# A graph layer on one core: one gathered tile of eighty becomes columns copied from node states turned in SBUF, with a new order on TensorE and the tail chunk in the middle

## The chip, the core and the metric

The kernel runs on one core of one Trainium2 chip. The metric is the device time of one launch in microseconds. A core has TensorE (PE, its weight loads PEld), VectorE (DVE), ScalarE (ACT), GpSimd (POOL) and SyncE (SP), each with its own instruction stream, and 16 DMA engines that SP, ACT and POOL give work to. TensorE reads SBUF and writes PSUM.

## What is computed

There are 12500 nodes with 64 features and 212500 edges, sorted by their destination node; every edge has 64 features of its own.

```python
h = maximum(layernorm(x), 0)                       # 12500 x 64
msg = relu(concat([h[src], edge_x], 1) @ W_pre + b_pre)   # 212500 x 128
z = segment_sum(msg, dst) / maximum(deg, 1)        # deg: edges of a node
out = x + (relu(z @ W_up + b_up) + h)              # where deg > 0, else x + h
```

All of it is in fp32.

## The kernel before

**Prologue.** The node features are loaded into the tile `nodes` (128 partitions x 98 rows of 64), normalized by ScalarE and VectorE in four pieces, and stored to the DRAM table `h_table` (lines 325 to 330). Each gather of h afterwards reads that table. The first ten chunks gather x instead and are normalized after the gather.

**Edges.** 512 edges are a chunk: four tiles of 128 edges, `comb[k]` with 128 partitions x 4 x 128, the first 64 columns the sources' h, the other 64 the edge's own features. There are 415 chunks and a tail of 20 edges. The first 15 chunks are written out; then 20 loop bodies of 20 chunks follow (`SC = 20`), the first of them unrolled, the rest in hardware loops in two halves with a block in the middle (`MIDDLE`) that counts edges outside their windows, for a slow path that these inputs don't take. A ring of ten `comb` buffers lies between the loaders and the compute: what fills chunk n's buffer waits until chunk n - 10 has been turned.

**Loading, three queues at once.**
- POOL: `gather_body` (line 476), one indirect DMA per tile (line 462), 128 rows of 256 bytes each. Four per chunk, but three in chunks 3, 10 and 17 of a body (`ROW_U`).
- The fourth tile of those three chunks comes as 128 single rows: SP issues 52 of them, ACT 76 (`fetch_rows`, line 271; `load_offsets`, line 265, puts up to 28 addresses at once into registers; ACT's loop is `fetch_tile`, line 568). Their addresses were worked out before the loop (`row_off`) and stored to a small DRAM table, from which SP loads `row_at`.
- SP also loads each chunk's edge features (line 289), indices, the node rows for the output, and stores the results.

**Compute of chunk n.** TensorE turns the four tiles (`turn`, line 625). VectorE copies the result from PSUM to `comb_t` (`evacuate`, line 876). TensorE multiplies by `w_pre` (`multiply`, line 631). VectorE takes the maximum with -b_pre, which is the message less its bias (`message`, line 882), and makes a one-hot matrix of each edge's place in a window of 64 nodes (`one_hot`, line 869). TensorE sums the messages per node as a product with the one-hot (`sum_window`, line 641). VectorE adds the window to the accumulator `acc`, the number of edges too (`add_window`: reduction line 892, additions lines 895 and 897; line 886 first loads the window's base into a register). TensorE's order in a body is turn n, products of n - 1, sums of n - 2; VectorE's is one-hot n, evacuation n, message n - 1, additions of n - 2.

**Output.** Twice a body 300 finished nodes are copied from `acc` (`stage`, line 918), projected by `w_up` on TensorE (`project`, lines 649 and 650), and finished on VectorE (`finish` and `project_done`, lines 903 to 922). Behind the loop the last chunks are drained, the tail of 20 edges runs through the same steps (lines 705 to 713, 995 to 1004), ACT stages the last 500 nodes (line 555), and they are projected and stored.

## Time and profile before

| | |
|---|---|
| median of 3 runs | 2037.03 us (2035.95 to 2037.93) |
| the profiled execution | 2036.56 us, span 2034.8 us |
| TensorE clock granted, mean | 0.795 of full speed |
| loop bodies | 20, of which 19 with row fetches |
| DMA | 129.78 MB, mean 64 GB/s |

Busy time in this profile leaves out register, branch, semaphore and DMA-issuing instructions; those of an engine's sequencer carry a q behind the engine's name (ACTq). "issue" is time in which an engine waited for nothing that the profile shows. A timeline row has the start and the duration in us, the engine, the line, the operation, and in brackets how long the engine had been idle and what ended that.

### The profile page before, as it was taken

How to read it: one execution, taken by the hardware profiler on the slowest of the kernel's cores; microseconds unless marked ns; L12 is line 12 of the kernel's file. 1: busy time of each engine (PE TensorE's matmuls, PEld its weight loads, DVE VectorE, ACT ScalarE, POOL GpSimd, SP SyncE). 2: the span in 40 equal slices, each digit the busy share in tenths (PEclk: the TensorE clock that was granted, in tenths of full speed). 3: DMA queues.
4: the chain of work that ended last, by engine and by line, in shares of the span. 5: the costliest groups of instructions: out<-in, count | busy, mean ns of one | idle time of the engine just before them, and what ended most of it. 6: DMA issues, size and time to landing. Idle time of an engine off the chain costs nothing.

```text
span 2034.8 us, 46744 instructions
## 1 busy us (share of the span) xinstructions
PE 1365.5 (67%) x8994; PEld 1318.9 (65%) x8994; DVE 1209.5 (59%) x2992; ACT 57.7 (3%) x107; POOL 1523.9 (75%) x1612
## 2 busy tenths in 40 slices
PE   1876666766676676766657576767767766766676
PEld 0866666666676676666656576667766766666665
DVE  7855555555556565655666565555555656565565
ACT  6500000000000000000000000000000000000000
POOL 7777777777777777777777777777777777777775
PEclk9878888777868777778878877787787778787778
DMA  6422232323222222223223322232323222222321
GB/s 182 96 57 59 59 63 59 62 57 66 62 61 60 61 60 61 59 61 60 60 58 63 62 62 62 59 62 59 67 59 62 60 61 60 62 62 60 62 56 28
DMA packets 381003, 129.78 MB, mean 64 GB/s; under 512 B 353526, under 2 KB 353869, under 8 KB 380601
## 3 DMA queue, kind: packets, MB, share of 16 engines
q1 hardware_dynamic: 320692, 73.29, 17.2%
q0 software_dynamic: 51328, 52.63, 12.2%
q14 instruction: 305, 2.50, 0.4%
q10 hardware_dynamic: 8664, 1.13, 0.3%
q8 instruction: 14, 0.23, 0.1%
HBM read 120.45 MB, written 6.43 MB: 62 GB/s over the span
## 4 chain that ended last, share of the span: by engine, by line
POOL 65%; issue 22%; DMA 6%; PE 4%; DVE 2%; POOLq 1%; ACT 1%; DVEq 0%; SPq 0%; ACTq 0%
POOL comb L462 65%; DMA comb<-h_table,src_idx 6%; PE bank L625 2%; PE bank L631 1%; ACT nodes L527 1%; PE bank L641 1%; DVE stats L760 1%; POOLq L482 1%; POOLq L460 0%; PE bank L649 0%; PE bank L650 0%; DMA nodes<-in_x_dram 0%; DVE nodes L770 0%; DVE e_stats L760 0%; DVE acc L822 0%
## 5 line engine op out<-in xcount | busy, mean ns | idle before, releaser
L462 POOL DMA_INDIRECT comb<-h_table,src_idx x1543 | 1462.8, 948 | 470.9 <-issue 459.0
L625 PE MATMUL bank<-ident,comb 128*128 128x128 f32 x1660 | 335.2, 337 | 609.4 <-DMA comb<-h_table,src_idx 587.6
L625 PEld LDWEIGHTS bank<-ident,comb 128*128 128x128 f32 x1660 | 226.4, 173 | 651.5 <-issue 419.2
L631 PE MATMUL bank<-w_pre,comb_t 128*128 128x128 f32 x3320 | 601.8, 342 | 29.8 <-ACT comb_t L550 26.9
L631 PEld LDWEIGHTS bank<-w_pre,comb_t 128*128 128x128 f32 x3320 | 561.4, 255 | 32.7 <-issue 24.6
L876 DVE COPY comb_t<-bank 128x512 f32<-128x512 f32 x400 | 275.6, 689 | 460.3 <-PE bank L625 455.4
L641 PEld LDWEIGHTS bank<-onehot,msg 128*128 128x128 f32 x3320 | 534.6, 244 | 1.9 <-DVE msg L882 1.8
L641 PE MATMUL bank<-onehot,msg 128*128 128x64 f32 x3320 | 532.5, 317 | 1.4 <-DVE msg L882 1.4
L882 DVE TENSOR_TENSOR msg<-bank,b_neg 128x512 f32<-128x512 f32 x415 | 286.0, 689 | 199.3 <-PE bank L631 194.9
L892 DVE TENSOR_REDUCE deg_win<-onehot 128x64 f32<-128x256 f32 x415 | 244.0, 588 | 51.8 <-issue 12.1
L869 DVE TENSOR_TENSOR onehot<-bank,rel_cols 128x256 f32<-128x256 f32 x415 | 172.9, 417 | 52.5 <-issue 52.5
L895 DVE TENSOR_TENSOR acc<-acc,bank 128x64 f32 x415 | 88.7, 214 | 28.7 <-PE bank L641 26.2
L897 DVE TENSOR_TENSOR acc<-acc,deg_win 128x64 f32 x415 | 94.7, 228 | 4.4
L584 ACT ACTIVATE comb_t<-bank 128x20 f32<-128x20 f32 x1 | 0.2, 188 | 1927.3 <-PE bank L705 1927.3
L649 PE MATMUL bank<-w_up,sums 128*75 128x65 f32 x324 | 52.6, 258 | 2.7 <-ACT sums L555 2.7
L650 PE MATMUL bank<-b_last,sums 128*75 128x65 f32 x324 | 52.0, 256 | 0.0
L462 POOL DMA_INDIRECT comb<-in_x_dram,first_idx x40 | 39.9, 997 | 13.9 <-issue 11.9
L649 PEld LDWEIGHTS bank<-w_up,sums 128*75 128x75 f32 x324 | 41.7, 174 | 2.8 <-issue 2.8
L650 PEld LDWEIGHTS bank<-b_last,sums 128*75 128x75 f32 x324 | 41.4, 173 | 0.0
L462 POOL DMA_INDIRECT comb<-h_table,first_idx x20 | 19.3, 964 | 7.6 <-issue 5.8
L527 ACT ACTIVATE nodes<-nodes,shift,rstd 128x64 f32<-128x64 f32 x68 | 23.0, 425 | 3.3 <-DVE shift L790 3.3
L517 ACT ACTIVATE acc<-zeros 128x2257 f32<-128x2257 f32 (+4 forms) x10 | 22.9, 2304 | 0.0
(101 smaller groups left out, 174.2 us busy)
## 6 DMA issues: line engine op xcount, KB each, us to landing
comb<-h_table ACTq DMA_DIRECT2D x4332, 0.2 KB
comb<-in_edge_attr_dram SPq DMA_DIRECT2D x415, 128.0 KB
comb<-h_table SPq DMA_DIRECT2D x2964, 0.2 KB
comb<-h_table,src_idx POOLq DMA_INDIRECT x1543
x_part<-in_x_dram SPq DMA_DIRECT2D x40, 75.0 KB
h_part<-h_table SPq DMA_DIRECT2D x40, 75.0 KB
out_dram<-res SPq DMA_DIRECT2D x40, 75.0 KB
nodes<-in_x_dram SPq DMA_DIRECT2D x3, 768.0 KB, 10.2
```

Of the source, the lines that this page charges most:

```text
L462: pool.indirect_dma_start(out=comb[k][:, j, 0:D], out_offset=None, in_=table[:, :], in_offset=bass.IndirectOffsetOnAxis(ap=index[:, j:j + ...
L625: last = pe.transpose(ps_t[k % 2][:, j * P:(j + 1) * P], comb[k][:, j, :], ident[:, :])
L631: last = pe.matmul(ps_m[k % 2][:, j * F:(j + 1) * F], comb_t[k % 2][:, j, :], w_pre[:, :], start=True, stop=True)
L641: last = pe.matmul(ps_w[k % 2][:, 0:WIN], msg[k % 2][:, j, :], onehot[k % U][:, j, :], start=(j == 0), stop=(j == J - 1))
L649: pe.matmul(o, own[:, 0, q, :], w_up[:, :], start=True, stop=False)
L650: last = pe.matmul(o, own[:, 1, q, :], b_last[:, :], start=False, stop=True)
L869: dve.tensor_tensor(onehot[k % U][:, :, :], ps_iota.unsqueeze(1).broadcast_to([P, J, WIN]), rel.unsqueeze(2).broadcast_to([P, J, WIN]), AL ...
L876: dve.tensor_copy(comb_t[k % 2][:, :, :], ps_t[k % 2][:, :].rearrange("p (j e) -> p j e", j=J)).then_inc(evacuated, 1)
L882: dve.tensor_tensor(msg[k % 2][:, :, :], ps_m[k % 2][:, :].rearrange("p (j f) -> p j f", j=J), b_neg[:, :].unsqueeze(1).broadcast_to([P, J ...
L892: dve.tensor_reduce(deg_win[:, :], onehot[k % U][:, :, :].rearrange("p j w -> p w j"), AX.X, ALU.add).then_inc(deg_summed, 1)
L895: dve.tensor_tensor(z, z, ps_w[k % 2][:, 0:WIN], ALU.add).then_inc(added, 1)
L897: dve.tensor_tensor(deg, deg, deg_win[:, :], ALU.add).then_inc(deg_added, 1)
```

## The change

One more tile of eighty is taken from POOL: the fourth tile of chunk 18 (`COL_U`) in bodies 1 to 19.

- After `h_table` is stored, TensorE turns `nodes` in place during body 0, two rows of nodes at a time: 49 transposes into a PSUM bank in 13 groups, each copied back by ACT (`turn_nodes`). Each node's h is then a half column (64 partitions) of one of 6272 columns.
- VectorE works out for each source of those tiles its column and its half (`columns_of_sources`, 13 small operations in a row between the first 15 chunks and body 0); SP stores both as DRAM tables behind body 0, and waits for the landing.
- In each body SP loads the tile's 128 column numbers and, to all partitions, its 128 halves. In chunks 2 to 17 VectorE loads 8 column numbers into registers per chunk and copies 8 columns of 128 x 1 from `nodes` to the tile `col`. In chunk 18 one operation keeps the right half of each column (`choose_half`), and TensorE multiplies it by `w_pre`'s first half, set twice (`multiply_cols`).
- TensorE's order becomes turn n, sums of n - 1, products of n; VectorE's becomes one-hot n, evacuation n, additions of n - 1, message n, copies.
- The tail chunk runs in the block in the middle; its gather stands in front of the loop. The last 500 nodes are projected straight from `acc`, 400 before the last chunk's sums and 100 behind them, for which the lowest window base of the last two chunks is raised to node 12400. `row_src` moves into a part of `acc` that is not yet in use.

The diff, cut to its core:

```diff
+    COL_U = (18,)
+    COL_AT = (range(2, 18),)
+    COL_AHEAD = (7,)
+    COL_TILES, COL_LOAD = len(COL_U), 8
+    COL_PART = P // len(COL_AT[0])
...
+    MP, MORE, LAST = 100, (4, 1), 2
+    MORE0 = [LOOP_FIN * FIN, N - MORE[1] * MP]
...
+        PAIRS_OF_ROWS = (NK + 1) // 2
+        TURNS = -(-PAIRS_OF_ROWS // 4)
+        TURN_AT = [*range(0, U + 1), *range(U + 4, 3 * U + 1)]
+        assert len(TURN_AT) == TURNS
+        assert PAIRS_OF_ROWS * 2 == NK + 1 and 2 * D == P
+        node_cols = nodes[:, :, :].rearrange("p k f -> p (k f)")
...
-        row_src = sb("row_src", [BODIES, ROW_TILES, CHUNK], i32)
+        row_src = acc[0:BODIES, 1, ZERO_PAST:ZERO_PAST + (ROW_TILES + COL_TILES) * CHUNK].bitcast(i32).rearrange(
+            "i (r e) -> i r e", r=ROW_TILES + COL_TILES)
...
+        col, col_h, col_half = ([sb(f"{name}{c}", [P, P]) for c in range(COL_TILES)] for name in ("col", "col_h", "col_half"))
+        col_at, w_twice = [sb(f"col_at{c}", [1, P], i32) for c in range(COL_TILES)], sb("w_twice", [P, F])
+        col_off, own_half = sb("col_off", [BODIES, COL_TILES * P], i32), sb("own_half", [P, 1])
...
+            def load_cols_at(i, c):
+                if not isinstance(i, int) or i > 1:
+                    sp.wait_ge(col_h_made[c], i - 1)
+                    sp.sem_inc(sp_rows_begun, 1)
+                own = slice(c * P, (c + 1) * P)
+                sp.dma_start(col_at[c][:, :], col_table[bass.ds(i, 1), own]).then_inc(col_at_in[c], 16)
+                sp.dma_start(col_half[c][:, :], half_table[bass.ds(i, 1), own].broadcast_to([P, P])).then_inc(col_at_in[c], 16)
...
+                        if u in COL_AHEAD and not first:
+                            load_cols_at(i, COL_AHEAD.index(u))
...
+            sp.wait_ge(col_off_made, 2)
+            sp.dma_start(col_table[:, :], col_off[:, :]).then_inc(col_table_stored, 16)
+            sp.dma_start(half_table[:, :], src_h).then_inc(col_table_stored, 16)
             sp.wait_ge(row_table_stored, 16)
+            sp.wait_ge(col_table_stored, 32)
             load_body(1)
...
+            pool.wait_ge(tail_in, 16 * 4)
+            pool.indirect_dma_start(
+                out=tail_comb[:, 0:D], out_offset=None, in_=h_table[:, :],
+                in_offset=bass.IndirectOffsetOnAxis(ap=tail_src[:, 0:1], axis=0),
+                bounds_check=None).then_inc(tail_h_in, 16)
...
-                               ROW_J if with_rows and u in ROW_U else J)
+                               ROW_J if with_rows and u in ROW_U + COL_U else J)
...
+            for d in (0, D):
+                act.activation(w_twice[d:d + D, :], w_pre[0:D, :], ACT.Copy).then_inc(w_twice_made, 1)
+            for t in range(TURNS):
+                act.wait_ge(nodes_turned, t + 1)
+                first, past = 4 * t * P, min(4 * (t + 1), PAIRS_OF_ROWS) * P
+                act.activation(node_cols[:, first:past], ps_n[:, 0:past - first], ACT.Copy).then_inc(nodes_swapped, 1)
...
+            def multiply_cols(n, k, c, uses):
+                pe.wait_ge(evacuated, n + 1)
+                for j in range(J - 1):
+                    pe.matmul(ps_m[k % 2][:, j * F:(j + 1) * F], comb_t[k % 2][:, j, :], w_pre[:, :], start=True, stop=True)
+                o = ps_m[k % 2][:, ROW_J * F:J * F]
+                pe.matmul(o, comb_t[k % 2][D:F, ROW_J, :], w_pre[D:F, :], start=True, stop=False)
+                pe.wait_ge(col_h_made[c], uses)
+                pe.matmul(o, col_h[c][:, :], w_twice[:, :], start=False, stop=True).then_inc(multiplied, 1)
+            def turn_nodes(t):
+                pe.wait_ge(nodes_swapped, t) if t else pe.wait_ge(h_stored, 16 * (len(PIECES) + 1))
+                for q in range(4 * t, min(4 * (t + 1), PAIRS_OF_ROWS)):
+                    last = pe.transpose(ps_n[:, q % 4 * P:(q % 4 + 1) * P], node_cols[:, q * P:(q + 1) * P], ident[:, :])
+                last.then_inc(nodes_turned, 1)
...
-                if n == 1:
+                if n >= 1:
+                    sum_window(n - 1, n - 1)
+                else:
                     pe.wait_ge(rel_cols_done, 4)
                     pe.wait_ge(weights_in, 16 * 4)
-                if n >= 1:
-                    multiply(n - 1, n - 1)
-                if n >= 2:
-                    sum_window(n - 2, n - 2)
+                multiply(n, n)
...
-                    multiply(n - 1, k - 1)
-                    sum_window(n - 2, k - 2)
-                    if u % (2 * U) == U + 3:
+                    sum_window(n - 1, k - 1)
+                    if u in COL_U and not first:
+                        multiply_cols(n, k, COL_U.index(u), i)
+                    else:
+                        multiply(n, k)
+                    if first and u in TURN_AT:
+                        if u == TURN_AT[0]:
+                            pe.wait_ge(bias_made, 1)
+                        if u == U + 4:
+                            pe.wait_ge(upd_made, 1)
+                        turn_nodes(TURN_AT.index(u))
+                    if u % (2 * U) == U + 1:
+                        if first:
+                            pe.wait_ge(nodes_swapped, sum(t < u for t in TURN_AT))
                         pe.wait_ge(staged, SB // 2 * i + (u // (2 * U) + 1))
-                        project(FP, FS)
+                        project(groups_of_sums(sums, FP, FS), FP, FS)
...
+            pe.transpose(ps_tail_t, tail_comb[:, :], ident[0:TAIL, 0:TAIL]).then_inc(tail_turned, 1)
+            pe.wait_ge(tail_evacuated, 1)
+            pe.matmul(ps_tail_m, tail_comb_t[:, :], w_pre[:, :], start=True, stop=True).then_inc(tail_multiplied, 1)
+            pe.wait_ge(tail_msg_ready, 1)
+            pe.matmul(ps_tail_w, tail_msg[:, :], tail_onehot[:, :], start=True, stop=True).then_inc(tail_summed, 1)
+            pe.wait_ge(tail_added, 2)
...
+            pe.wait_ge(added, CHUNKS - LAST)
+            pe.wait_ge(deg_added, CHUNKS - LAST)
+            pe.wait_ge(upd_made, LOOP_FIN)
+            project(sums_of(MORE0[0], MP, MORE[0]), MP, MORE[0], more_ps[0])
             sum_window(CHUNKS - 1, CHUNKS - 1)
-            pe.wait_ge(msg_ready, DONE)
-            pe.wait_ge(added, CHUNKS - 1)
-            pe.matmul(ps_w[CHUNKS % 2][:, 0:WIN], msg[CHUNKS % 2][0:TAIL, 0, :], tail_onehot[:, :], start=True, stop=True
-                      ).then_inc(summed, 1)
-
-            pe.wait_ge(upd_made, LOOP_FIN)
-            for e in range(EXTRA):
-                pe.wait_ge(staged, LOOP_FIN + e + 1)
-                project(NP, 2, more_sums[e], more_ps[e])
+            pe.wait_ge(added, CHUNKS)
+            pe.wait_ge(deg_added, CHUNKS)
+            project(sums_of(MORE0[1], MP, MORE[1]), MP, MORE[1], more_ps[1])
...
+            def load_places(i, u, part):
+                for c, at in enumerate(COL_AT):
+                    if u in at:
+                        if u == at[0] and part == 0:
+                            dve.wait_ge(col_at_in[c], 32 * i)
+                            dve.sem_inc(cols_begun, 1)
+                        first = COL_PART * (u - at[0]) + COL_LOAD * part
+                        places = nc.values_load_multi_w_load_instructions(
+                            col_at[c][0:1, first:first + COL_LOAD], engines=[mybir.EngineType.DVE], min_val=0,
+                            max_val=PAIRS_OF_ROWS * P - 1, skip_runtime_bounds_check_because="the sources are nodes")[1]
+                        return [(c, e, place) for e, place in zip(range(first, first + COL_LOAD), places)]
+                return []
+            def copy_columns(columns):
+                for c, e, place in columns:
+                    copied = dve.tensor_copy(col[c][:, e:e + 1], node_cols[:, bass.ds(place, 1)])
+                    if e == P - 1:
+                        copied.then_inc(cols_copied[c], 1)
+            def choose_half(i, c):
+                dve.wait_ge(cols_copied[c], i)
+                dve.scalar_tensor_tensor(out=col_h[c][:, :], in0=col_half[c][:, :], scalar=own_half[:, 0:1], in1=col[c][:, :],
+                                         op0=ALU.is_equal, op1=ALU.mult).then_inc(col_h_made[c], 1)
...
+                with_cols = not isinstance(i, int)
                 for u in range(SC):
                     n, k = SC * i + (FIRST + u), FIRST + u
                     one_hot(n, k)
+                    if with_cols and u in COL_U:
+                        choose_half(i, COL_U.index(u))
+                    if u % (2 * U) == U + 3:
+                        finish(2 * i + u // (2 * U), u // (2 * U), i + 1)
+                    if u % (2 * U) == U + 1:
+                        stage(2 * i + u // (2 * U), n - 1)
                     evacuate(n, k)
-                    if u % (2 * U) == U + 2:
-                        stage(2 * i + u // (2 * U), n - 2)
-                    message(n - 1, k - 1)
-                    add_window(n - 2, k - 2)
-                    if u % (2 * U) == U + 4:
-                        finish(2 * i + u // (2 * U), u // (2 * U), i + 1)
+                    columns = load_places(i, u, 0) if with_cols else []
+                    add_window(n - 1, k - 1)
+                    message(n, k)
+                    for part in range(1, COL_PART // COL_LOAD if with_cols else 0):
+                        columns += load_places(i, u, part)
+                    copy_columns(columns)
...
+            columns_of_sources()
             body(0)
+            dve.wait_ge(nodes_swapped, TURNS)
```

## Rows read from the trace of the kernel before

**Rows 1.** Page, part 1, busy time and share of each engine
```profile
PE 1365.5 (67%) x8994; PEld 1318.9 (65%) x8994; DVE 1209.5 (59%) x2992; ACT 57.7 (3%) x107; POOL 1523.9 (75%) x1612
```

**Rows 2.** Page, part 4, chain that ended last
```profile
POOL 65%; issue 22%; DMA 6%; PE 4%; DVE 2%; POOLq 1%; ACT 1%; DVEq 0%; SPq 0%; ACTq 0%
```

**Rows 3.** Windows of POOL alone: start:end, length, POOL busy (count), clock, DMA share, GB/s
```profile
82.70:182.70 100.00, 75.64 (x80) 0.81 0.31 65
200.00:2000.00 1800.00, 1361.54 (x1437) 0.79 0.29 61
```

**Rows 4.** Waits of POOL: us in total, times, longest
```profile
POOL comb L462 <- PE bank L625: 11.9, 39, 0.3
```

**Rows 5.** Timeline of the last stretch: start, us, engine, line
```profile
2012.59 1.09 PE L625 MATMUL bank<-ident,comb 128*128 128x128 f32 x4 [2.60 <-DMA comb<-h_table,src_idx]
...
2015.12 0.95 POOL L462 DMA_INDIRECT comb<-h_table,src_idx  x1 [0.30 <-issue]
...
2017.62 0.63 PE L625 MATMUL bank<-ident,comb 128*128 128x128 f32 x4
...
2031.87 0.29 DVE L911 TENSOR_TENSOR more_res<-upd,more_xh 125x128 f32<-125x128 f32 x1
```

**Rows 6.** ACT's row fetches in the timeline, and register loads of line 266
```profile
1000.64 9.36 ACTq L274 DMA_DIRECT2D comb<-h_table  x28
...
L266 ACTq TENSOR_LOAD <-row_at x171: 1528/1909/2234, 154.9 to 1994.3; - x171
```

**Rows 7.** SP: its waits from 160 to 1990, and an edge load in its timeline
```profile
SPq L289 <- PE bank L625: 105.9, 94, 7.6
...
1043.83 0.55 SPq L289 DMA_DIRECT2D comb<-in_edge_attr_dram  x1
```

**Rows 8.** DVE: timeline in a backlog, timeline without one, register load, line 911's group
```profile
1075.97 0.59 DVE L892 TENSOR_REDUCE deg_win<-onehot 128x64 f32<-128x256 f32 x1
...
1076.70 0.22 DVE L897 TENSOR_TENSOR acc<-acc,deg_win 128x64 f32 x1
1076.84 0.42 DVE L869 TENSOR_TENSOR onehot<-bank,rel_cols 128x256 f32<-128x256 f32 x1
1077.18 0.68 DVE L876 COPY comb_t<-bank 128x512 f32<-128x512 f32 x1
1077.77 0.68 DVE L882 TENSOR_TENSOR msg<-bank,b_neg 128x512 f32<-128x512 f32 x1
1078.37 0.58 DVE L892 TENSOR_REDUCE deg_win<-onehot 128x64 f32<-128x256 f32 x1
...
1005.29 0.69 DVE L882 TENSOR_TENSOR msg<-bank,b_neg 128x512 f32<-128x512 f32 x1 [1.01 <-PE bank L631]
...
1006.10 0.60 DVE L892 TENSOR_REDUCE deg_win<-onehot 128x64 f32<-128x256 f32 x1
...
L886 DVEq TENSOR_LOAD <-base_ok x415: 299/305/548, 58.3 to 2023.9; - x139
...
L911 DVE TENSOR_TENSOR res<-upd,xh 75x256 f32<-75x256 f32 x40 | 16.8, 420 | 1.4
```

**Rows 9.** PE's products of two chunks in the timeline
```profile
1067.97 1.91 PE L631 MATMUL bank<-w_pre,comb_t 128*128 128x128 f32 x8
...
1071.18 1.06 PE L631 MATMUL bank<-w_pre,comb_t 128*128 128x128 f32 x8
```

**Rows 10.** DVE's waits for issue: us in total, times, longest
```profile
DVE onehot L869 <- issue: 52.5, 27, 3.4
...
DVE deg_win L892 <- issue: 12.1, 19, 1.6
```

**Rows 11.** POOL and DVE near one copy of line 918; an operation of one column
```profile
611.29 0.46 DVE L918 COPY sums<-acc 128x600 f32 x1
611.39 1.18 POOL L462 DMA_INDIRECT comb<-h_table,src_idx  x1 [0.30 <-issue]
...
L981 DVE TENSOR_SCALAR outside<-ext x1: 143/143/143, 1065.8 to 1065.8; 128x1 f32<-128x1 f32 x1
```

More of the change, by code:

```diff
@@ L66, in gnn_kernel @@
     assert len(SP_PARTS) == SC and all((U + u) % RING not in (U - 1, RING - 1) for u in ROW_U)
+    COL_U = (18,)
[3 more added lines that the diff above has]
+    COL_PART = P // len(COL_AT[0])
+    assert all(len(at) * COL_PART == P and at[-1] < u for at, u in zip(COL_AT, COL_U))
+    assert len({(U + u) % RING for u in ROW_U + COL_U} | {U - 1, RING - 1}) == ROW_TILES + COL_TILES + 2
     NK = N // P
@@ L231, in gnn_kernel @@
         idx_loads_begun, gathers_begun = sem("idx_loads_begun"), sem("gathers_begun")
+        col_off_made, col_table_stored = sem("col_off_made"), sem("col_table_stored")
+        col_at_in, cols_copied, col_h_made = ([sem(f"{name}{c}") for c in range(COL_TILES)]
+                                              for name in ("col_at_in", "cols_copied", "col_h_made"))
+        nodes_turned, nodes_swapped, w_twice_made = sem("nodes_turned"), sem("nodes_swapped"), sem("w_twice_made")
+        cols_begun = sem("cols_begun")
         turned, evacuated, multiplied = sem("turned"), sem("evacuated"), sem("multiplied")
@@ L422, in _ @@
             store_result(LOOP_FIN - 1, 1)
-            for e in range(EXTRA):
+            for e in range(2):
                 sp.wait_ge(more_ready, e + 1)
-                sp.dma_start(nodes_of(out, after_loop(e), NP), more_res[e][:, :, :]).then_inc(more_stored, 16)
+                sp.dma_start(nodes_of(out, MORE0[e], MP, MORE[e]), more_res[e][:, :, :]).then_inc(more_stored, 16)
             flag = sp.value_load(n_outside[0:1, 0:1], min_val=0, max_val=FLAG_MAX)
@@ L582, in _ @@
                     fetch_tile(i, r)
-            act.wait_ge(turned, DONE)
-            act.activation(comb_t[CHUNKS % 2][:, 0, 0:TAIL], ps_t[CHUNKS % 2][:, 0:TAIL], ACT.Copy).then_inc(evacuated, 1)
-            act.wait_ge(added, DONE)
-            act.wait_ge(deg_added, DONE)
-            act.wait_ge(projected, LOOP_FIN)
-            for e in range(EXTRA):
-                stage(after_loop(e), more_sums[e])
             flag = act.value_load(n_outside[0:1, 0:1], min_val=0, max_val=FLAG_MAX)
@@ L598, in _ @@
                     act.wait_ge(g_acc_done, 1)
-                    act.wait_ge(projected, b + (LOOP_FIN + EXTRA))
+                    act.wait_ge(projected, b + (LOOP_FIN + 2))
                     stage(b * 2 * NP)
@@ L651, in project, with sums_of @@
                 last.then_inc(projected, 1)
+            def sums_of(first, p, s):
+                return acc[:, :, first:first + s * p].rearrange("q c (s p) -> q c s p", s=s)
             for n in range(FIRST):
@@ L673, in body @@
                     uses = SC // RING * i + (k // RING + 1)
-                    rows = [r for r in range(ROW_TILES) if (ROW_U[r] - u) % RING == 0]
-                    if rows and (not isinstance(i, int) or i > 0):
-                        r = rows[0]
-                        tiles = (SC // RING * J - 1) * i + (J * (k // RING + 1) + (0 if u >= ROW_U[r] else 1))
-                        if u == ROW_U[r]:
+                    first = isinstance(i, int) and i == 0
+                    less = [v for v in ROW_U + COL_U if (v - u) % RING == 0]
+                    if less and not first:
+                        tiles = (SC // RING * J - 1) * i + (J * (k // RING + 1) + (0 if u >= less[0] else 1))
+                        if u in ROW_U:
+                            r = ROW_U.index(u)
                             pe.wait_ge(rows_by_sp[r], ROW_BY_SP * i)
@@ L984, in _ @@
             dve.tensor_copy(n_outside[:, :], n_outside_f[:, :]).then_inc(flag_ready, 1)
-            dve.wait_ge(more_in, 32 * EXTRA)
-            for e in range(EXTRA):
+            dve.wait_ge(more_in, 32 * 2)
+            for e in range(2):
                 dve.tensor_tensor(more_xh[e][:, :, :], more_x[e][:, :, :], more_h[e][:, :, :], ALU.add
                                   ).then_inc(more_xh_made, 1)
+            base = dve.value_load(base_ok[0:1, CHUNKS:CHUNKS + 1], min_val=0, max_val=N - 1)
@@ new lines, in _ @@
+            z, deg = acc[:, 0, bass.ds(base, WIN)], acc[0:TAIL, 1, bass.ds(base, WIN)]
+            dve.wait_ge(tail_turned, 1)
+            dve.tensor_copy(tail_comb_t[:, :], ps_tail_t).then_inc(tail_evacuated, 1)
+            dve.wait_ge(tail_multiplied, 1)
+            dve.tensor_tensor(tail_msg[:, :], ps_tail_m, b_neg[0:TAIL, :], ALU.max).then_inc(tail_msg_ready, 1)
+            dve.wait_ge(added, AT_MIDDLE - 1)
+            dve.wait_ge(deg_added, AT_MIDDLE - 1)
+            dve.wait_ge(tail_summed, 1)
```

132 lines of the change are left out of this document (71 added, 61 removed).

## The prediction

> **What bounds the kernel now.** I read the page's busy shares first [rows 1]: GpSimd is the busiest engine, TensorE and VectorE stand at 67 and 59%. The chain of waits [rows 2] then says what ends last: GpSimd's gathers on line 462 and the "issue" time between them make up most of it. The group and the window rows [rows 3] give the pace. 1437 gathers lie in 1800 us, so one starts every 1.253 us, of which 0.948 is its own time. GpSimd hardly waits for anyone: 11.9 us in all for TensorE [rows 4]. A loop body of 20 chunks is 80 tiles, of which 3 come as single rows from SP and ACT, so it has 77 gathers and lasts about 97 us. TensorE, VectorE and the row fetches only have to keep up, and have nine chunks of ring (some 40 us) to be late in.
>
> **What one gather fewer is worth.** Bodies 1 to 19 lose one gather each, 77 to 76: 19 x 1.253 = 23.8 us off GpSimd's line. The tail's gather moves from behind the last chunk to before the loop; there it stands in GpSimd's line and costs 1.25 us. Net -22.5 us.
>
> **The end.** The last chunk's last gather ends at 2016.07 and that chunk is turned at 2017.62 [rows 5]; from there to the end of the span it is 17.2 us now, with the tail chunk, two message-and-sum rounds and two projections of 250 nodes in it. After the change: turn and summing of the preceding chunk 2.5 us, its products 1.7 to 1.9 (the slow pace of [rows 5, 9]), then 400 nodes are projected (eight pairs of about 0.3, 2.4) while the message is made, the last sum 1.2, the additions 0.5, a projection of 100 nodes 0.6, VectorE's four small steps 1.0, and from the last result to the end 2.7 as now (2031.87 + 0.29 in [rows 5] to 2034.8). That is 13.5 us: -3.7, between -2.5 and -5.
>
> **The start.** Two small fills, one or two small steps on VectorE and one more load on SP stand ahead of the stored h table, which GpSimd waits for; at 0.14 us apiece, as the small operation of [rows 11], I put +0.5 (0 to 2).
>
> **What lies beside other work.** (a) Turning the 98 rows of nodes in SBUF: 49 transposes on TensorE and 13 copies on ACT in body 0. They delay chunks that have the ring's 40 us; what is late next is ACT's first row tile. ACT starts it at 154.9 now [rows 6]; it will have to wait for the 13th copy, in chunk 30, whose gathers end 16 chunks of 5.0 us behind 82.7 [rows 3], near 165: 10 to 15 us later. A tile costs ACT 31 us (below) of a ring of 43, so that room is used up once and grows back by about a microsecond a body: 0, at worst the 10 us. (b) The steps that split the sources into column and half, 13 small ones after the first 15 chunks, at 0.14 to 0.4 each: 2 to 5 us once on VectorE. (c) The tail chunk in the middle: seven operations one behind the other, by the short rows of [rows 8, 11] some 0.4 to 0.8 us each with their hand-overs, so 3 to 6 us once for TensorE and VectorE, and none for GpSimd. (d) The tables are stored behind body 0, and SP then waits for their landing, some 2 us with nothing urgent behind it: the edge loads queued there run nine chunks ahead. (e) TensorE's extra product in chunk 18, two matmul passes per body: 0.3 us, in its idle time.
>
> **The row fetchers.** ACT issues 28 rows in 9.36 us [rows 6], 0.334 each, and 9 register loads of 1.91 per body: 228 x 0.334 + 9 x 1.91 = 93.4 us. GpSimd's body will be 76 x 1.253 = 95.2. ACT's margin shrinks from 3.9 to 1.8 us. SP still waits 105.9 us for TensorE over 1830 us [rows 7], 5.6 per body; it loses 1.25 of that to the shorter body, and two more loads per body take some 0.55 each: 3 us are left. Neither becomes the bound by these rows, but ACT is the second closest.
>
> **VectorE is the closest.** In chunks 2 to 17 of each body it now loads 8 column numbers into registers and makes 8 copies of 128x1. The nearest rows: VectorE's load of one number takes 0.305 us (line 886 in [rows 8]), ACT's of 28 numbers 1.91 [rows 6]; in a straight line 8 take 0.7, the slower of the two sequencers may need 0.9, and I take 0.8 (ends 0.3 and 1.9). A copy with one register address: from the start of the addition at 1076.70 to the start of the one-hot at 1076.84 [rows 8] is 0.14 us, with a register operation for the address between them; so 8 x 0.14 = 1.1 (the 128x1 operation itself takes 0.143 [rows 11], which allows from 0.09 overlapped to 0.25 with more register work: 0.7 to 2.0).
>
> Now one backlogged chunk, start to start on VectorE. One-hot to evacuation 0.34. Evacuation to reduction: the load of the window's base takes 0.81 from an operation's start when nothing hides it (1005.29 to 1006.10 [rows 8]); behind the 8-number load, less what the sequencer runs ahead, 1.5. Reduction, two additions, to the message 0.87. Message to the first copy 0.60. Copies 1.14. Sum 4.45 us. The change's new order makes this also a circle with TensorE: evacuation, products of the same chunk, message, copies, one-hot, evacuation. With products at 1.06 us it is shorter than the sum above; at the lower clock they take 1.92 [rows 9], the message then waits until 2.7 us behind the evacuation instead of 2.4, and the chunk is 4.8. I take 4.6. The other four chunks take 2.4 backlogged now, 3.2 in the new order. A body: 16 x 4.6 + 4 x 3.2 + two finishes of 1.6 (three operations of 0.42, as line 911 in [rows 8], and two of 0.14 to 0.2) and two stagings of 0.46 [rows 11] + the choice of the half 0.3 + the waits for issue in front of one-hot and reduction, 64.6 us over 19 bodies [rows 10] = 3.4: 94.5 us, between 92 and 98. GpSimd's body is 95.2. So VectorE just keeps up, at 99%, where its spare time was over a third. It then cannot make up the 9 us that the middle already costs and the 5 of (b) and (c) within the loop, and some of that lag stands at the end: +4 (0 to 10).
>
> **Sum.** -22.5 - 3.7 + 0.5 + 4 = -21.7 us. The profiled execution took 2036.56 with a span of 2034.8; that makes 2014.9. The median of the runs shown is 0.5 higher, so 2015.3 against it; I say 2015.
>
> **A rule that speaks against it.** The copies read and write SBUF in fp32. A rival lies in what the 128x600 copy on line 918 does: it began at 611.29 and ran 0.46 us, and the gather that began at 611.39 took 1.18 us [rows 11], where the mean is 0.948. It delayed GpSimd until the copy had ended, and its length is worth 0.24 us of GpSimd's line. Whether a copy of a single column does so too, no row shows; it is rival 2. The Trainium skill's page "SBUF — State Buffer" (SBUF: two separate sides) has an fp32 copy within SBUF take the port pair that GpSimd needs for its descriptors, as an exclusive lock; by that, the trace agrees for the long copy, all 128 short ones of a body would be such holds. The Trainium skill's page "Advanced Engine Details and Errata" (VectorE Performance Modes) lets the two-port mode begin only where the outermost count is even, or odd and over one; by that the single-column copies would delay nobody.
>
> **Rivals.**
> 1. VectorE becomes the bound (the other side). The place is the circle in chunks 2 to 17; the price is 16 x 19 = 304 times whatever the chunk is longer than I think. Each 0.1 us more per chunk is 1.6 us a body and 30 us in all. Break-even against now is a body of 96.3, a chunk of 4.7. At a body of 98 the time is 2015 + 19 x 2.8 = 2068; at 97, 2049. For it: the sum is within 1% of the bound, a copy may need more than one register operation. Against it: in the backlog of [rows 8] VectorE's operations follow one another without a gap, and TensorE's products there are at the fast pace of [rows 9]. Chance 0.24.
> 2. The single-column copies hold GpSimd's port as line 918 does. If each is its own short hold of about 0.1 us, 128 of them meet a gather's start some 8 to 10 times a body at 0.05 each: 9 us, 2024. If a group of 8 holds it throughout its 1.14 us, 16 groups at about 0.5 make 8 us a body: 2170. Chance 0.06, mostly the former.
> 3. ACT becomes the bound: its 1.8 us of margin are less than the irregularity of its waits (it waits when the slot isn't free, and cannot make that up). Then the body goes to 95.7 to 96.5 and the time to 2022 to 2036. Chance 0.07.
> 4. The change does not do what it says: the windows' lower bound raised for the last two chunks could send the kernel through its slow path, or the copies could lie outside the loop. With 17 edges a node, chunk 413 starts at about node 12438, above 12400, so hardly: 0.01.
>
> **How the numbers follow.** My forecast, GpSimd still the bound, has 0.62 and 2008 to 2025. Rivals 1 and 3 in part still end faster. The range runs from 2008 (no lag, the better end) to 2060 (rival 1 up to a body of 97.5); outside lie rival 1's worse half, about 0.10, the port's worse case and a better end than I think. A measurement of this kernel can tell about 0.2%, 4 us, from no change: faster 0.70, within 0.04, slower 0.26.
>
> **What would show it.** Right: GpSimd has 1524 gathers from h in the loop with still 1.25 us from start to start and hardly any wait; a body of 95.2 us; copies 0.14 us apart in groups of 8; VectorE's wait for TensorE's turns nearly gone in chunks 2 to 17; 13 to 14 us from the last turn to the end. Wrong: GpSimd waits for TensorE's turns and its "issue" idle grows (rival 1: TensorE's products wait for the evacuation and no longer its turns for gathers); gathers beside the copies last over 1 us (rival 2); turns wait for ACT's rows (rival 3).

## The result, and the profile after

| | before | after |
|---|---|---|
| median | 2037.86 us (2035.95 to 2040.13, 14 runs) | 2032.75 us (2028.74 to 2035.92, 14 runs) |
| profiled execution | 2036.56, span 2034.8 | 2033.03, span 2031.2 |

The ratio is 0.9973 (95% interval 0.9965 to 0.9982): 5 us less, where 22 were forecast. The busy shares and the chain of waits of the page after:

```profile
PE 1488.8 (73%) x9085; PEld 1342.2 (66%) x9085; DVE 1347.4 (66%) x5462; ACT 65.3 (3%) x119; POOL 1504.6 (74%) x1593
...
ACTq 71%; issue 18%; PE 4%; DVE 3%; POOL 1%; ACT 1%; DVEq 1%; DMA 1%; SPq 0%; POOLq 0%
ACTq L313 56%; ACTq L305 15%; PE bank L686 2%; POOL comb L518 1%; PE bank L713 1%; ACT nodes L583 1%; DVE stats L849 1%; DVE msg L1025 0%; PE bank L680 0%; DVEq L1029 0%; DVE col L998 0%; DMA nodes<-in_x_dram 0%; DVE comb_t L1019 0%; DMA comb<-h_table 0%; DVEq L990 0%
```

The busy shares answer to [rows 1] and changed little. The chain is another one altogether: GpSimd led it with 65% [rows 2] and now has 1%; ScalarE's sequencer has 71%, with the single-row DMAs of `fetch_rows` (line 313 after) and their register loads (line 305). In the busy shares ScalarE stands at 3%, as instructions that issue DMAs aren't counted there.

**GpSimd did what was forecast.** Its gathers in the trace, and the waits that concern it and the turns:

```profile
L518 POOL DMA_INDIRECT comb<-h_table,src_idx x1524: 940/944/1227, 84.0 to 1992.7; - x191
```

```profile
PE bank L680 <- DMA comb<-h_table,src_idx: 85.7, 60, 3.7
...
PE bank L680 <- DMA comb<-h_table: 71.4, 16, 7.4
PE bank L680 <- issue: 60.3, 28, 6.0
ACT nodes L641 <- PE bank L704: 60.2, 13, 13.5
...
POOL comb L518 <- PE bank L680: 11.3, 37, 0.3
```

The same two waits of the turns in the kernel before:

```profile
PE bank L625 <- DMA comb<-h_table,src_idx: 587.6, 309, 4.4
...
PE bank L625 <- DMA comb<-h_table: 10.3, 5, 2.5
```

The last gather starts at 1992.7, 22.4 us ahead of the 2015.12 of [rows 5]; the forecast took 22.5 off this line (and added 0.5). But TensorE's turns (line 680) now wait 71.4 us, where it was 10.3, for DMAs from `h_table` without an index tile: those are the single rows. The waits for GpSimd's gathers (`h_table,src_idx`) fell from 587.6 to 85.7 us. From body 4 on, all but two turns of a row tile start 2.9 to 4.7 us behind the end of ScalarE's last issue for it; in the kernel before it was 7 to 18 us in the first ten bodies, and came down to 2.4 to 7.5 in the last three.

**ScalarE never rests.** A few pieces of the chain of waits, start and length in us; the eighteen longest "issue" pieces of the loop all look like these:

```profile
262.94 0.05 ACTq L644
262.99 2.69 issue
265.68 0.04 ACTq L644
...
553.80 2.76 issue
...
1718.09 2.45 issue
...
1813.99 2.63 issue
1816.93 1.90 ACTq L305
...
1911.26 2.52 issue
```

Between 553.80 and 1911.26 lie 14 bodies: (1911.26 - 553.80) / 14 = 96.96 us a body. That is ScalarE's own pace, as no wait of its queue for a free slot stands in the chain. At the end of each body 2.4 to 2.9 us pass between two instructions of line 644, which is the loop itself: there it jumps back. Its register loads run from 168.6 to 1999.2:

```profile
L305 ACTq TENSOR_LOAD <-row_at x171: 1520/1898/2172, 168.6 to 1999.2; - x171
```

**VectorE kept up.** One backlogged chunk in the timeline, with GpSimd and SP beside it, and the granted clock of two stretches (the fourth column; 1.00 is 2.4 GHz, 0.50 is 1.2):

```profile
1604.80 0.68 DVE L1025 TENSOR_TENSOR msg<-bank,b_neg 128x512 f32<-128x512 f32 x1
...
1605.40 0.57 DVE L998 COPY col<-nodes 128x1 f32 x8
...
1605.89 0.42 DVE L1012 TENSOR_TENSOR onehot<-bank,rel_cols 128x256 f32<-128x256 f32 x1
1606.22 0.68 DVE L1019 COPY comb_t<-bank 128x512 f32<-128x512 f32 x1
...
1607.38 0.60 DVE L1035 TENSOR_REDUCE deg_win<-onehot 128x64 f32<-128x256 f32 x1 [0.49 <-issue]
...
1608.27 0.68 DVE L1025 TENSOR_TENSOR msg<-bank,b_neg 128x512 f32<-128x512 f32 x1
...
1608.87 0.57 DVE L998 COPY col<-nodes 128x1 f32 x8
...
1609.06 0.94 POOL L518 DMA_INDIRECT comb<-h_table,src_idx  x1 [0.30 <-issue]
...
1610.31 0.94 POOL L518 DMA_INDIRECT comb<-h_table,src_idx  x1 [0.30 <-issue]
```

```profile
1600.00:1612.00 12.00, 9.23 (x71) 1.00 0.29 60
1634.00:1641.00 7.00, 7.00 (x30) 0.50 0.31 60
```

From message to message it takes 1608.27 - 1604.80 = 3.47 us. Eight copies take 0.57; each lasts 0.143, so they start (0.57 - 0.143) / 7 = 0.061 apart. The gather at 1609.06 starts amid eight copies and takes its 0.94, the next one starts 1.25 later: no hold.

**The end** in the timeline:

```profile
2003.82 3.55 ACTq L313 DMA_DIRECT2D comb<-h_table  x12
...
2008.61 0.65 PE L680 MATMUL bank<-ident,comb 128*128 128x128 f32 x4 [1.29 <-issue]
...
2011.04 0.60 PE L680 MATMUL bank<-ident,comb 128*128 128x128 f32 x4
...
2018.61 1.06 PE L680 MATMUL bank<-ident,comb 128*128 128x128 f32 x4
...
2029.08 0.23 DVE L1054 TENSOR_TENSOR more_res<-upd,more_xh 100x64 f32<-100x64 f32 x1
```

ScalarE's last row is issued at 2007.37, fifteen us after GpSimd's last gather, and TensorE turns that chunk (412) at 2008.61, then the two that had long been complete. From the last turn to the end of the span it is 2031.2 - 2018.61 = 12.6 us, against 17.2 before.

### The profile page after: what moved, and what is told of

Same layout as the page of the kernel before. It is cut to its first block, busy times and chain, and to the rows that moved or that the text cites. A ratio compares the mean times of both kernels' runs of the same rounds, so it can differ in the third digit from the quotient of the medians.

```text
span 2031.2 us, 52278 instructions
## 1 busy us (share of the span) xinstructions
PE 1488.8 (73%) x9085; PEld 1342.2 (66%) x9085; DVE 1347.4 (66%) x5462; ACT 65.3 (3%) x119; POOL 1504.6 (74%) x1593
## 4 chain that ended last, share of the span: by engine, by line
ACTq 71%; issue 18%; PE 4%; DVE 3%; POOL 1%; ACT 1%; DVEq 1%; DMA 1%; SPq 0%; POOLq 0%
ACTq L313 56%; ACTq L305 15%; PE bank L686 2%; POOL comb L518 1%; PE bank L713 1%; ACT nodes L583 1%; DVE stats L849 1%; DVE msg L1025 0%; PE bank L680 0%; DVEq L1029 0%; DVE col L998 0%; DMA nodes<-in_x_dram 0%; DVE comb_t L1019 0%; DMA comb<-h_table 0%; DVEq L990 0%
## 5 line engine op out<-in xcount | busy, mean ns | idle before, releaser
L518 POOL DMA_INDIRECT comb<-h_table,src_idx x1524 | 1444.8, 948 | 465.2 <-issue 453.3
L686 PE MATMUL bank<-w_pre,comb_t 128*128 128x128 f32 x3168 | 586.0, 342 | 162.5 <-DVE comb_t L1019 124.0
L686 PEld LDWEIGHTS bank<-w_pre,comb_t 128*128 128x128 f32 x3168 | 507.9, 243 | 193.2 <-DVE comb_t L1019 149.0
L713 PEld LDWEIGHTS bank<-onehot,msg 128*128 128x128 f32 x3320 | 517.1, 237 | 166.8 <-DVE msg L1025 150.9
L713 PE MATMUL bank<-onehot,msg 128*128 128x64 f32 x3320 | 559.5, 324 | 86.5 <-DVE msg L1025 84.9
L680 PE MATMUL bank<-ident,comb 128*128 128x128 f32 x1660 | 339.1, 342 | 227.9 <-DMA comb<-h_table,src_idx 85.7
L680 PEld LDWEIGHTS bank<-ident,comb 128*128 128x128 f32 x1660 | 255.9, 179 | 251.3 <-issue 219.3
L998 DVE COPY col<-nodes 128x1 f32 x2432 | 176.1, 144 | 0.0
L694 PE MATMUL bank<-w_pre,comb_t 128*128 128x128 f32 x114 | 28.2, 411 | 40.1 <-DVE comb_t L1019 40.1
L694 PEld LDWEIGHTS bank<-w_pre,comb_t 128*128 128x128 f32 x114 | 22.9, 292 | 42.8 <-DVE comb_t L1019 42.8
```

The lines of the kernel that those rows point to most:

```text
L518: pool.indirect_dma_start(out=comb[k][:, j, 0:D], out_offset=None, in_=table[:, :], in_offset=bass.IndirectOffsetOnAxis(ap=index[:, j:j + ...
L680: last = pe.transpose(ps_t[k % 2][:, j * P:(j + 1) * P], comb[k][:, j, :], ident[:, :])
L686: last = pe.matmul(ps_m[k % 2][:, j * F:(j + 1) * F], comb_t[k % 2][:, j, :], w_pre[:, :], start=True, stop=True)
L713: last = pe.matmul(ps_w[k % 2][:, 0:WIN], msg[k % 2][:, j, :], onehot[k % U][:, j, :], start=(j == 0), stop=(j == J - 1))
L998: copied = dve.tensor_copy(col[c][:, e:e + 1], node_cols[:, bass.ds(place, 1)])
```

## The experiments

Two theories. **A:** ScalarE's row fetches are a second line beside GpSimd's, 96.9 us a body: half a microsecond longer than GpSimd's 96.4 before the change, which ScalarE's room of nine chunks still absorbed, and 1.7 longer than GpSimd's 95.2 after it. **Rivals:** VectorE's copies (B), SP's fetches (C), or the turned nodes hold the change back; or the gather was never worth 1.25 us. For the first four runs the kernel before had 2035.70 us in the median of 23 runs, for the next four 2035.85 (10 runs), for the last three 2034.98 (15 runs).

**1. Four rows of each fetched tile from ScalarE to SP**, in the kernel after and in the one before.

```diff
-    ROW_SP = 52
+    ROW_SP = 56
```

After:

> The changed kernel with 56 rows of each row tile issued by SP and 72 by ACT (52 and 76 in the change), so 12 issues of 0.33 us leave ACT in each body. Theory A: ACT's own loop, 96.9 us a body in the change's trace (228 issues, nine register loads and a gap of 2.6 us at the loop's branch), is the bound, and GpSimd's body of 95.2 us is not. Then ACT's body falls to 92.9 and the bound returns to GpSimd: its last gather ends near 1994, the time is 2010 to 2017, a ratio to the kernel before of 0.987 to 0.990. Theory B: VectorE with its register loads and copies is the bound; then nothing moves, 2032 plus or minus 2. Theory C: SP, which now has 4 us more a body, becomes the bound; then the time lies at 2025 to 2035 and turns wait for SP's rows.

Measured: 2061.14 us, ratio 1.013 (1.0114 to 1.0145). Before:

> The kernel before with the same 56 and 72 rows. GpSimd is its bound with 77 gathers, 96.4 us a body, and ACT at 96.9 only falls behind by some 0.5 us a body, from 2.6 us behind its gate to 17 at the end, within the ring. Theory A: no change beyond 0.2%, 2037 plus or minus 3. If ACT already cost the kernel before something, it is 1 to 8 us faster.

Measured: 2040.56 us, ratio 1.0024 (1.0014 to 1.0034). Theory A's expectation for the first failed, and C's was still too low. For the second, A allowed no change beyond 0.2% and at most 2040 us, and missed by a little. The chain of waits of the first says why:

```profile
SPq 51%; issue 20%; POOL 13%; PE 7%; DVE 4%; DMA 3%; DVEq 1%; ACT 1%; POOLq 0%; ACTq 0%
SPq L313 30%; POOL comb L518 13%; SPq L305 9%; SPq L328 8%; PE bank L686 2%; DMA h_part<-h_table 2%; DMA comb<-h_table,src_idx 1%; PE bank L713 1%; PE bank L680 1%; ACT nodes L583 1%; SPq L391 1%; SPq L401 1%; SPq L324 1%; DVE stats L849 1%; PE bank L694 1%
```

ScalarE is gone from it and SP is the bound; in the second, SP's sequencer leads the chain too, with 41%. Twelve rows a body more, and the two more register loads that go with them (152 in place of 114 in the run), are more than SP can bear. So there are three lines close together, not two, and this pair doesn't tell A from the others.

**2. The gather back.** The kernel after, in which GpSimd gathers chunk 18's tile as well (all else of the change stays).

```diff
-                               ROW_J if with_rows and u in ROW_U + COL_U else J)
+                               ROW_J if with_rows and u in ROW_U else J)
...
```

> The changed kernel with everything it adds, but GpSimd gathers the tile of chunk 18 again, 77 gathers a body, so nothing is saved on GpSimd. Theory A: since ACT's 96.9 us a body is the bound either way and GpSimd's body is 96.4, the time stays within 0.2% of the change, 2031 to 2036, ratio about 0.997 to 0.999: the gather taken away brought nothing. Theory B or any theory in which the gather's 23.8 us were gained and then lost to something else: slower than the change by more than 5 us, 2038 to 2056.

Measured: 2037.15 us (11 runs), ratio 1.0003 (0.9994 to 1.0012), above A's expectation (2036 us, 0.999), and by the ratios (1.0003 against 0.9973) 0.3%, 6 us, slower than the change, where the other theory asked for more than 5. So this run alone doesn't decide: the gather did bring something within the change, but 6 us and not 23.8. Its chain has ScalarE's sequencer at 48% and GpSimd at 22%.

**3. No copies.** The kernel after without VectorE's register loads and column copies; the half is chosen from a tile of zeros.

```diff
-                with_cols = not isinstance(i, int)
+                with_cols = False
...
```

> The changed kernel without VectorE's 16 register loads and 128 copies in each body; the chosen half is made of a tile of zeros, so the part of h of one tile in eighty is left out of the result. Theory A: VectorE was not the bound, the time stays at 2029 to 2033. Theory B (VectorE bound): it falls to 2010 to 2018.

Measured: 2029.93 us (9 runs), ratio 0.9974 (0.9964 to 0.9984), the ratio of the change itself, with ScalarE at 71% of the chain as there. 2432 copies cost nothing that can be measured; rival 1 of the prediction and theory B fall.

**4. The gather alone.** The kernel before with 76 gathers; nobody fills the tile that is left out.

```diff
-                               ROW_J if with_rows and u in ROW_U else J)
+                               ROW_J if with_rows and u in ROW_U + (18,) else J)
...
```

> The kernel before with nothing changed but that GpSimd leaves out the gather of chunk 18's fourth tile in bodies 1 to 19 (76 gathers a body); the tile keeps what lay in its buffer, so one tile in eighty has wrong h. Theory A: ACT's row fetches, 96.9 us a body, bound the kernel before almost as closely as GpSimd's 96.4, so nearly nothing is won: ratio 0.997 to 1.000, and turns wait for ACT's rows. GpSimd alone as the bound, as the prediction had it: 23.8 us less, ratio 0.987 to 0.990.

Measured: 2027.85 us (5 runs), ratio 0.9952 (0.9938 to 0.9965). Faster than A expected (0.997 at least), and far slower than GpSimd alone would give (0.990 at most). Its chain:

```profile
ACTq 68%; issue 20%; POOL 5%; PE 3%; DVE 2%; ACT 1%; DMA 1%; SPq 0%; DVEq 0%; POOLq 0%
```

and its last three turns:

```profile
2004.14 1.11 PE L625 MATMUL bank<-ident,comb 128*128 128x128 f32 x4 [10.59 <-issue]
...
2007.89 0.61 PE L625 MATMUL bank<-ident,comb 128*128 128x128 f32 x4
...
2011.14 0.61 PE L625 MATMUL bank<-ident,comb 128*128 128x128 f32 x4
```

ScalarE's last row is issued at 2002.95, against 2002.48 in the kernel before: its line didn't move. GpSimd's became 24 us shorter, TensorE stood idle for 10.59 us before the turn of chunk 412, whose fourth tile is ScalarE's (the bracket gives no releaser, only issue), and the last turn came 6.5 us earlier than the 2017.62 of [rows 5]. So before the change ScalarE's line was shorter than GpSimd's by 6.5 us over the whole run: that, and not 24, is what can be had on GpSimd alone.

**5. Nodes not turned.** The kernel after without the 49 transposes and 13 copies, so that ScalarE starts its rows 12 us earlier (158.2 in place of 170.7) and the copied columns hold wrong values.

```diff
-                        turn_nodes(TURN_AT.index(u))
...
-                act.activation(node_cols[:, first:past], ps_n[:, 0:past - first], ACT.Copy).then_inc(nodes_swapped, 1)
```

> The changed kernel without the 49 transposes and 13 copies that turn the nodes, so that the copied columns hold the wrong values (one tile in eighty). ACT then begins its first row tile about 14 us earlier, 157 instead of 171. Theory A, ACT bound from there to the end: 10 to 14 us less than the change, ratio to the kernel before 0.990 to 0.993. If ACT's late start is made up within the loop: unchanged, 0.997.

Measured: 2029.32 us (6 runs), ratio 0.997 (0.9958 to 0.9982), no difference from the change that its interval can tell, and not the 0.990 to 0.993 of theory A: the other branch of the expectation was met. Within the loop ScalarE then waits for free slots in the first body, which gives back about half of its earlier start: its last row is issued at 2000.9, 6.4 us before 2007.37. The late start costs at most a few us.

**6. ScalarE relieved, four rows of each fetched tile issued by nobody.** The kernel after, ScalarE issues 72 of its 76 rows.

```diff
-                for first in range(ROW_SP, P, ROW_LOAD):
+                for first in range(ROW_SP + 4, P, ROW_LOAD):
...
```

> The changed kernel in which ACT issues 72 of its 76 rows of each row tile and nobody the other four (those four rows of three tiles in eighty keep old data). SP's work is that of the change. Theory A: ACT's body falls from 96.9 to 92.9 us, SP's own needs about 95, GpSimd's 95.2: ratio 0.987 to 0.991, and the time between GpSimd's last gather and the end falls from 38 us to under 25. If ACT is not the bound: 0.997.

Measured: 2012.99 us (4 runs), ratio 0.9888 (0.9873 to 0.9903). Its chain:

```profile
POOL 61%; issue 21%; PE 8%; DVE 4%; DMA 3%; ACT 1%; POOLq 1%; DVEq 1%; SPq 0%
```

Its last gather and last turn:

```profile
1994.55 1.01 POOL L518 DMA_INDIRECT comb<-h_table,src_idx  x1 [0.31 <-issue]
...
1998.28 1.06 PE L680 MATMUL bank<-ident,comb 128*128 128x128 f32 x4
```

Twelve issues fewer a body, and the transfers that go with them, and the time is 2 us below the forecast 2015, with GpSimd at the head of the chain as forecast. From GpSimd's last gather to the end it is 16.5 us, where the change has 38.5. ScalarE now waits at its slots: its last row is issued at 1972.0, 16 us before that chunk is turned. This is what theory A expected; the next experiment shows that it isn't the missing transfers.

**7. A split that SP can bear.** The kernel after, computing everything, with 56 rows on SP and 72 on ScalarE in one of the three row tiles only: first the first tile, then the second.

```diff
-    ROW_SP = 52
+    ROW_SP = (56, 52, 52)
...
-                for first in range(ROW_SP, P, ROW_LOAD):
+                for first in range(ROW_SP[r], P, ROW_LOAD):
...
```

> The changed kernel with 56 rows on SP and 72 on ACT for the first of the three row tiles, 52 and 76 for the others. The first run showed SP with 98.9 us a body at 56 rows for all three, so 96.2 here; ACT 95.6. Theory: the slowest of the three loaders sets the body, 96.2 or a little more instead of 96.9: 8 to 14 us less than the change, ratio 0.990 to 0.994. If it takes ACT and SP to be slow together, or their issues slow one another: no gain, 0.996 to 1.000.

Measured: 2016.33 us (4 runs), ratio 0.990 (0.9885 to 0.9915). With (52, 56, 52):

> The changed kernel with SP issuing 56 and ScalarE 72 rows of the second row tile in place of the first. Theory A (only the sum of ScalarE's work in a body counts): as with the first tile, 2010 to 2020, ratio 0.988 to 0.992. Theory B (the place of the relief decides, since the first tile's rows are due first): 2020 to 2032, ratio 0.993 to 0.998.

Measured: 2014.51 us (4 runs), ratio 0.990 (0.9885 to 0.9916). Both beat both kernels; which tile is lightened makes no difference that can be told. Four rows a body moved, none left out, take the ratio from 0.9973 to 0.990: 0.73%, some 15 us. Neither run is free of the row fetchers: ScalarE's sequencer has 19% of the chain in the first, SP's 25% in the second, and GpSimd 40 and 35%.

**8. The same split without the change.** The kernel before, with 77 gathers:

> The kernel before with SP issuing 56 and ScalarE 72 rows of the first row tile only. Theory A (before: GpSimd, at 77 gathers a body, and ScalarE, at 96.9 us a body, lie side by side; relieving ScalarE alone leaves GpSimd's 96.4 us a body): 2028 to 2038, ratio 0.996 to 1.001, ScalarE's share of the chain gone. Theory B (ScalarE alone bounded before): ratio 0.990 to 0.994 as in the change with the same split.

Measured: 2035.69 us (11 runs), ratio 1.0004 (0.9995 to 1.0013), GpSimd 65% of the chain. And with 76:

> The kernel before with the seventy-seventh gather of a body left out (no engine does that tile's work, so its sums lack chunk 18's tile) and SP issuing 56 and ScalarE 72 rows of the first row tile. Theory A (with ScalarE relieved the gather is worth what the forecast gave it, and the change's own machinery costs little): 2008 to 2016, ratio 0.986 to 0.991, at most 6 us below the change with the same split. Theory B (the turned h and the column copies hold the change back): over 6 us below the change with the same split, under 2008.

Measured: 2011.73 us (4 runs), ratio 0.9883 (0.9868 to 0.9899). The four runs make a square (us, and the ratio to the kernel before):

| | 77 gathers | 76 gathers |
|---|---|---|
| rows 52/76 | 2035.8 | 2027.9 (0.9952) |
| rows 56/72 in one tile | 2035.7 (1.0004) | 2011.7 (0.9883) |

Relieving ScalarE alone brings nothing, taking the gather alone 8 us, both 24: 19 x 1.253, as the prediction's first term has it. Two lines of nearly the same length lie side by side, and the time goes by the longer.

The last gather and the last turn of this run, and below them those of the change with the same split:

```profile
1990.39 0.94 POOL L463 DMA_INDIRECT comb<-h_table,src_idx  x1 [0.30 <-issue]
...
1992.96 0.63 PE L626 MATMUL bank<-ident,comb 128*128 128x128 f32 x4 [1.61 <-DMA comb<-h_table,src_idx]
```

```profile
1993.07 0.94 POOL L519 DMA_INDIRECT comb<-h_table,src_idx  x1 [0.30 <-issue]
...
2000.68 1.06 PE L681 MATMUL bank<-ident,comb 128*128 128x128 f32 x4
```

They tell what the rest of the change costs with this split. The spans are 2010.4 and 2013.4. The last gather starts 2.7 us later (1.25 of it is the tail's gather); from it to the last turn it is 7.6 us in place of 2.6, 5.0 more; from the last turn to the end 12.7 in place of 17.4, 4.7 less. Sum: +2.7 + 5.0 - 4.7 = +3.0, the difference of the spans. Most of the 5.0 is not the new order of VectorE and TensorE by itself: in experiment 6, where ScalarE isn't in the way, it is 1998.28 - 1994.55 = 3.7 us from last gather to last turn, little more than 1 us above the 2.6 here.

## Why the prediction was wrong, point by point

**The step that failed** is "The row fetchers": 228 x 0.334 + 9 x 1.91 = 93.4 us for ScalarE's body, hence "ACT's margin shrinks from 3.9 to 1.8 us" (by the prediction's own 77 x 1.253 = 96.5 it was 3.1 and not 3.9 before the change). ScalarE's body takes 96.9 us. The sum left out the 2.4 to 2.9 us at the jump back of the loop and under a microsecond of hand-overs between loads and issues, together 3.5 us. By its own bound, GpSimd's 95.2, the margin was minus 1.7. Rival 3 is what happened, with the right name, the right sign (turns wait for ACT's rows) and too small a chance, 0.07. Its body of "95.7 to 96.5" is 96.9. That its 2022 to 2036 holds the 2032.75 is in part luck: at 19 times what a body is longer, as rival 1 is priced, 1.7 us make 32 and the time 2047. In bodies 1 to 3 turns still come up to 12 us behind ScalarE's last row, so the first bodies cost less. Its reason, waits that can't be made up, was not the cause: in the kernel after ScalarE doesn't wait, it is simply the longest.

**Where the miss lies.** The profiled execution took 2033.03, 18.1 us more than the forecast 2014.9. GpSimd's last gather starts 0.4 earlier than forecast (1992.7 against 1993.1). From it to the last turn 2.5 and a lag of 4 were counted, 6.5 us; it took 2018.61 - 1992.72 = 25.9, which is 19.4 more. The end took 12.6 in place of 13.5, 0.9 less. 19.4 - 0.4 - 0.9 = 18.1: the whole miss stands between GpSimd's last gather and the last turn, where TensorE waits for ScalarE's rows of chunk 412.

The rows had it. In [rows 6] the register loads run from 154.9 to 1994.3. The last of them is the third load of the third tile, 85 us into its body (two tiles of 31.4, two loads of 1.9 and 56 issues of 0.334), so 18 bodies took 1994.3 - 154.9 - 85 = 1754 us, 97.5 each: no faster than GpSimd. That left open whether ScalarE followed GpSimd or its own pace. The trace of before tells it: its first row of a body comes 2.6 us behind the turn that frees the slot in body 1 (1.9 of it is the register load) and 17 us behind in bodies 17 to 19. So it waited for its slot at the start and no longer at the end. Its bodies start 105.2 us apart the first time and 101.6 once in the middle, and otherwise 96.7 us apart in the mean: its own pace, slower than GpSimd's 96.5, with the room of the ring to fall back in.

**What one gather fewer is worth**: right for GpSimd (last gather at 1992.7, forecast 1993.1, and 95.2 us a body as forecast), and right for the time as soon as nothing else is as long (24 us in experiment 8). In this kernel 6.5 of it could be had.

**Where the profiled executions differ**, by last turns and last issues: ScalarE's line was 6.5 us shorter than GpSimd's (-6.5); its last row is issued 4.4 us later than in experiment 4 (+4.4, of the 13.8 us by which it starts later, the first row at 170.7 in place of 156.9); from that row to the last turn it takes 11.2 us in place of 8.2 (+3.0), as the last chunks go through the new circle of VectorE and TensorE; the end is 4.6 shorter (-4.6). Sum -3.7; the spans differ by 3.6. So what the measured gain owes to the gather is about used up by the late start and the slower last chunks, and what is left is about the size of the shorter end. These are single executions; by its median, experiment 5 shows no effect of the late start that is clear of noise.

**The end**: 12.6 us measured, 13.5 forecast; the gain of 3.7 was 4.6. The terms that the prediction lists add up to 12.7 or 12.8 and not to 13.5, so the terms were nearly right and the addition was not. **The start**: GpSimd's first gather of the loop stands at 84.0 where it was at 82.7, but the 1.2 between the tail's gather, now at 82.80, and that one is already in the net -22.5. The start itself costs 82.80 - 82.69 = 0.1, forecast 0.5 (0 to 2). **(a)** ScalarE started 13.8 us later, within "10 to 15", but that this room "grows back by about a microsecond a body" rested on the failed step. Most of it was made up because ScalarE no longer waited for slots: its second body starts 97.4 us behind its first, where it was 105.2, and its last row comes 4.9 us later than before the change. Of **(b)** to **(e)** nothing stands in the chain with more than 1%.

**VectorE is the closest** was wrong by size. The copies take 0.57 us, not 1.14; from evacuation to reduction, with the load of eight numbers, it is 1607.38 - 1606.22 = 1.16, not 1.5. Load and copies apart, every piece agrees to 0.02. A chunk takes 3.47 us, not 4.45. (The prediction's terms for the whole body add up to 94.2, not 94.5.) At the lower clock, as in the second window above, turns follow 4.6 us apart, forecast 4.8, and there TensorE is the one that is full. So rival 1, at 0.24, had a place and no price (experiment 3). Of the lag of +4 there are 1.2 us where ScalarE is relieved (experiment 6), and 5.0 where the row fetchers still have a part in it (experiment 8).

**Rival 2** did not occur: GpSimd's gathers keep their 1.25 us beside the copies, and the group mean is 948 ns as before. The 516 gathers that run while a column is copied take 945 ns in the mean, the other 1008 take 950. The single-column copy behaves unlike the copy of 600 columns in [rows 11]. The Trainium skill's page "Advanced Engine Details and Errata" (VectorE Performance Modes) lets the two-port mode begin only where the outermost count over one is even in source and destination, or odd and equal in both; by that rule, the trace agrees. By a hold for every fp32 copy within SBUF, as the prediction read the Trainium skill's page "SBUF — State Buffer" (SBUF: two separate sides), it does not.

**SP** was to have 3 us left in a body. Experiment 1 moves twelve issues to it, 12 x 0.33 = 4 us, and two register loads beside them, and it becomes the bound: the estimate agrees with that.

The Trainium skill's page "DMA: Bandwidth & Descriptors" (Issuing engines are not separate DMA queues) calls the sequencer's time to initiate a DMA usually small relative to the DMA itself. For a single row of 256 bytes the trace agrees: its issue takes 0.33 us, and from the end of the last issue to the turn of its chunk another 1.2 us pass (2007.37 to 2008.61), the shortest of all the row tiles. For the sum it does not: 228 issues a body stand one behind another, and with their loads they are the bound, while the DMA engines are busy 32% of the time.

## What to carry to other kernels

Before you price a reduction of the busiest line, give every engine a pace of its own: first to last instruction over the number of bodies, and how far it lies behind what frees its work, early and late. A sum of parts leaves out jumps and hand-overs; here it was 3.5 us short in 96.9, and a margin of 1.8 us made of such a sum is none. Where two lines are of nearly the same length, shortening one pays only down to the other (here 8 us of 24), and a little work moved to where a third has room (here four rows of 384) can be worth more than the large change beside it.

## What was not expected of the hardware

- The jump back of a hardware loop of three tiles costs ScalarE's sequencer 2.4 to 2.9 us in each body, 2.7% of it.
- Eight VectorE copies of one column from a register's address start 0.061 us apart, though each lasts 0.143; eight numbers are loaded to registers in 0.60 us, 28 on ScalarE in 1.9.
- ScalarE's sequencer, which the page of the profile shows at 3% as an engine, is the bound of this kernel: DMA issues are not counted as busy.
